# Output products directly behind the scores of each slot, and small orders in slots 0 to 4 and 28

**Profile.** The page is one execution under the profiler, slowest core; times in us unless marked ns, Lnnn a source line. Parts: engine busy times, 40 slices in busy tenths (PEclk is TensorE's granted clock), DMA queues, the critical chain, the costliest instruction groups (busy, mean ns, idle before and its releaser), DMA issues.

```text
span 277.7 us, 5363 instructions
## 1 busy us (share of the span) xinstructions
PE 260.8 (94%) x2040; PEld 248.1 (89%) x2040; DVE 223.2 (80%) x405; ACT 151.9 (55%) x226; POOL 145.5 (52%) x98
## 2 busy tenths in 40 slices
PE   8988798989999999999999999999999979999991
PEld 8957587978999999999999999999999979999980
DVE  2887979599996788988858799899898778547983
ACT  4587854965482765664735355746353453424662
POOL 1588775994854525518445355194454334222651
PEclk9999999999999999999999999999999999999996
DMA  6962340107300010000000000000000000100012
GB/s 230 318 217 87 107 152 9 41 0 234 108 0 2 0 40 1 2 0 2 1 0 2 1 2 0 4 0 2 0 0 2 0 2 0 41 0 2 1 38 76
DMA packets 9032, 11.99 MB, mean 43 GB/s; under 512 B 518, under 2 KB 6448, under 8 KB 9008
## 3 DMA queue, kind: packets, MB, share of 16 engines
q1 hardware_dynamic: 8864, 11.53, 12.9%
q10 hardware_dynamic: 144, 0.13, 0.1%
HBM read 10.61 MB, written 1.05 MB: 42 GB/s over the span
## 4 chain that ended last, share of the span: by engine, by line
PE 66%; DVE 8%; POOL 4%; issue 3%; ACT 2%; POOLq 0%; DVEq 0%; ACTq 0%
PE ps L532 14%; PE ps L407 12%; PE ps L498 8%; PE ps L500 8%; PE ps L479 6%; PE ps L568 5%; PE ps L517 4%; PE ps L437 3%; PE ps L597 2%; PE ps L504 2%; POOL by_sin L1393 2%; DVE qf L994 1%; ACT x_all L841 1%; DVE kft L994 1%; POOL q_lo L1398 1%
## 5 line engine op out<-in xcount | busy, mean ns | idle before, releaser
L1398 POOL TENSOR_TENSOR q_lo<-qf,q_hi 128x512 fp32r<-128x512 f32 x31 | 46.8, 1510 | 37.1 <-ACT q_hi L705 37.1
L1393 POOL TENSOR_TENSOR by_sin<-by_sin,cos_sin 128x1024 f32<-128x1024 f32 x18 | 46.0, 2556 | 34.2 <-ACT by_sin L705 34.2
L705 ACT ACTIVATE by_sin<-ps 64x1024 f32<-64x1024 f32 (+1 forms) x40 | 39.1, 978 | 28.2 <-PE ps L407 27.8
L407 PE MATMUL ps<-xc_lo,w_hi 128*128 128x256 f32 x144 | 41.0, 285 | 3.9 <-DVE by_cos L976 1.5
L500 PE MATMUL ps<-state,qf 128*128 128x129 f32 x224 | 43.3, 275 | 0.0
L407 PE MATMUL ps<-xc_hi,w_hi 128*128 128x256 f32 x144 | 40.6, 282 | 0.0
L407 PE MATMUL ps<-xc_hi,w_lo 128*128 128x256 f32 x144 | 40.6, 282 | 0.0
L532 PE MATMUL ps<-wo_hi,at_lo 128*128 128x256 f32 x124 | 35.3, 285 | 0.4 <-DVE at_lo L1083 0.4
L1419 POOL TENSOR_TENSOR w_hi<-by_cos,w_hi 114x256 fp32r<-114x256 f32 (+1 forms) x23 | 16.7, 738 | 35.9 <-ACT w_hi L705 35.8
L976 DVE TENSOR_TENSOR by_cos<-ps,cos_sin 128x1024 f32<-128x1024 f32 x18 | 22.0, 1221 | 16.8 <-ACT by_sin L705 16.7
L532 PE MATMUL ps<-wo_lo,at_hi 128*128 128x256 f32 x124 | 34.8, 281 | 0.0
(11 more groups left out here) (135 smaller groups left out, 689.7 us busy)
## 6 DMA issues: line engine op xcount, KB each, us to landing
raw_ffn<-wo_t SPq DMA_DIRECT2D x4, 512.0 KB, 4.1
raw_ffn<-wq_t SPq DMA_DIRECT2D x3, 512.0 KB, 10.0
raw_ffn<-w_t SPq DMA_DIRECT2D x2, 682.0 KB, 4.9
xt<-x_t SPq DMA_DIRECT2D x4, 256.0 KB, 5.5
cos_sin<-tables SPq DMA_DIRECT2D x4, 256.0 KB, 3.8
x_all<-x_seq SPq DMA_DIRECT2D x1, 1024.0 KB, 6.4
out<-x_all SPq DMA_DIRECT2D x7, 128.0 KB, 1.7
raw_ffn<-w_t SPq DMA_DIRECT2D x1, 570.0 KB
```

The lines of the kernel that those rows point to most:

```text
L407: last = nc.tensor.matmul(dst[:, h, :], wp[:, k, h * P:(h + 1) * P], xp[:, k, :], start=(k == 0 and m == 0), stop=(k == KT - 1 and m == 2))
L705: return nc.scalar.activation(out_ap, in_ap, ACT.Copy)
L1393: nc.gpsimd.tensor_tensor(by_sin[u % 2][:, :, :], by_sin[u % 2][:, :, :], sin, ALU.mult).then_inc(g_sin, 1)
L1398: nc.gpsimd.tensor_tensor(q_lo[n % 2][:, :, :], qf[(GROUPS * pair + g) % 2][:, :, c * P:(c + 1) * P], q_hi[n % 2][:, :, :].bitcast(F32), A ...
```

**Starting point.**

- median of 3 runs (lowest, highest): 279.17 us (279.02, 279.81)
- profiled execution: 279.45 us, span 277.7 us
- TensorE busy: 260.8 us, 94% of the span
- VectorE busy: 223.2 us, 80%
- ScalarE / GpSimd busy: 151.9 us, 55% / 145.5 us, 52%
- TensorE busy in the first 80 us: 71.3 us, idle 8.7 us
- chain that ended last: TensorE 66%, VectorE 8%, GpSimd 4%

**Reference program.**

```python
q = rope(x @ Wq.T); k = rope(x @ Wk.T); v = x @ Wv.T       # 16 / 4 / 4 heads of 128
qf, kf = elu(q) + 1, elu(k) + 1
# scan over tokens s:
state = state + kf[s][:, None] * v[s][None, :]; z = z + kf[s]
out[s] = (qf[s] @ state) / (qf[s] @ z + 1e-6)
x = layernorm(x + out @ Wo.T)
g = silu(x @ w1q.T) * (x @ w3q.T)                          # w1q, w3q, w2q: ternary times a scale, 682 hidden
x = layernorm(x + g @ w2q.T)
```

**Change tried.** On TensorE the output products of slot n-2 move ahead of the slot's items. The raw value projection of chunk 2 moves from slot 2 to slot 1. In slot 28 the turn of the attention of slot 27 moves behind the attention. On ScalarE the split of x for pair 1 stands earlier in slot 2, and on VectorE a few operations of slots 0, 2 and 4 are put in another order.

```diff
--- before.py
+++ after.py
@@ -612,7 +612,9 @@
                         turn_k(1, ps[:, 7, :])
                         project(3, 0)
                         project(3, 1)
-                elif j == 1 and pair:
+                elif n == 1:
+                    project_v_raw(2)
+                elif j == 1:
                     project(unit(pair, 4), 0)
                     project(unit(pair, 4), 1)
                 elif j == 2 and more:
@@ -622,7 +624,6 @@
                     else:
                         project(4, 0)
                         project(4, 1)
-                        project_v_raw(2)
                 elif j == 3 and more:
                     if pair == 0:
                         project(nxt, 0)
@@ -645,9 +646,9 @@
             def slot(n):
                 pair, j = divmod(n, 8)
                 scores(n)
-                items(n)
                 if n >= 2:
                     out_project(n - 2)
+                items(n)
                 if j == 3 and pair == 1:
                     pe.wait_ge(a_v, 5)
                     pe.wait_ge(a_abs, 3)
@@ -663,9 +664,12 @@
                         turn_x1(pair - 1, misc_ps)
                 if j in (6, 7) and pair + 1 < PAIRS:
                     turn_k(2 * pair + j - 4, misc_ps)
-                if n:
+
+                if n and n != 28:
                     turn_attn(n - 1)
                 attend(n)
+                if n == 28:
+                    turn_attn(n - 1)
 
             pe.wait_ge(v_ones, 1)
             for _ in range(WARM_UP):
@@ -864,6 +868,8 @@
                     swap_halves(unit(pair, 3))
                 if j == 0 and pair:
                     copy_v(2 * pair + 1)
+                if n == 2:
+                    split_x(1)
                 if (n == 2) if pair == 0 else (j == 1):
                     swap_halves(unit(pair, 4))
                 if j == 2 and more:
@@ -877,7 +883,6 @@
                 if n == 1:
                     split_weight(6)
                 if n == 2:
-                    split_x(1)
                     split_weight(7)
                 if n == 3:
                     split_weight(8)
@@ -1222,6 +1227,8 @@
                         feature(unit(pair, 2))
                         times_cos(unit(pair, 3))
                     else:
+                        times_cos(2)
+                        first_k_low(1)
                         rotated(2)
                 if j == 1:
                     if pair == 0:
@@ -1258,10 +1265,12 @@
                         make_scales()
                 if j == 4:
                     feature(unit(pair, 4))
-                    if more:
+                    if more and pair:
                         rotated(nxt)
                     if more:
                         times_cos(nxt + 1)
+                    if pair == 0:
+                        rotated(nxt)
                 if j == 5:
                     if more:
                         feature(nxt)
@@ -1330,8 +1339,6 @@
             first_q_low()
             first_rotated(1, 1)
             first_feature(1, 1)
-            times_cos(2)
-            first_k_low(1)
             dve.wait_ge(s_const, 16)
             for n in range(SLOTS):
                 slot(n)
```

**Predicted.** The prediction took TensorE to bound the stretch touched most, 80 to 110 us. It set 14 us lost in new waits for at_lo against 3 us won, giving 290.5 us, with 281 to 299 as the range.

**After the run.** The kernel now needs 17.2% more time.

| | before | changed |
|---|---|---|
| median of the runs | 279.22 us | 326.81 us |
| lowest, highest | 279.02, 279.81 | 326.39, 328.99 |
| span of the profiled execution | 277.7 us | 325.1 us |
| TensorE busy / idle in the span | 260.8 / 16.9 us | 278.3 / 46.8 us |
| mean granted clock of TensorE | 0.992 | 0.940 |

The ratio is 1.172, with a 95% interval of 1.166 to 1.177: the change costs 47.6 us. The span grew by 47.4 us, and that splits into 29.9 us more idle time and 17.5 us more busy time of TensorE, which had the same number of instructions.

What follows compares the result with a forecast made beforehand.

Steps and rivals of the forecast that it cites:

- TensorE, full from 80 to 110 us: The stretch the change touches most: TensorE busy for all of 30 us, with no idle time to pay for waits.
- The wait of slot 10: Slot 10: the output products wait for at_lo, about 3.6 us, a wait that is new.
- 6.8 less 3.1: Slots 9 and 10: at_lo ends 6.8 us after the swap began; scores end 3.1 us after the projection.
- the last pair: Gates of the last pair: estimated loss of 3 us.
- The small orders and slot 28: Reorderings in slots 0 to 4 may give 2 us, the covered x1t_lo wait in slot 28 0.7; together about 3.
- slots 2 and 4 of each of pairs 1 to 3: Same at_lo chain as slot 10; 2 to 3 us each for five more, about 11 us lost.
- overlap: Across the estimated waits: some of the loss overlaps, leaving 14 us lost in sum.
- The way to the other side: VectorE and ScalarE run ahead, waits for at_lo shrink below 1 us in all: 276.5 us; chance of faster 0.10.

Runs made afterwards that it cites:

- the small orders alone: Changed kernel with the output products put back behind each slot's items, leaving only the reorderings of slots 0 to 4 and slot 28: 275.95 us, ratio 0.9886.

**Why the prediction had the direction but missed the size.**

**The main cause.** The output products of slot n-2, put ahead of the projections of slot n, must wait for at_lo, the low part of their input. VectorE runs its list in order and makes at_lo behind work that waits for ScalarE to swap the halves of the projection of slot n-1, so at_lo comes late, and TensorE, which was busy for 94% of the span before, stands still. With this move alone the kernel took 327.6 us, with the rest of the change alone 275.95 us, against 279.3 us before. TensorE had one wait of 0.4 us for at_lo before and had 22, of 35.9 us in total, in the changed kernel. Behind the five longest and two shorter ones it ran at half clock for a while. Filling the five with matmuls that change nothing brought back 11.0 us in one run, and 5.0 us in another that fell to half clock in two further places.

**What was right.** Forecast: slower, because at_lo stands in VectorE's list behind work that waits for the projection of the slot before, and TensorE, full from 80 to 110 us, can't pay for the wait. That is the mechanism. The wait of slot 10 was put at 3.6 us (its own terms, 6.8 less 3.1, give 3.7) and measured 3.71. The waits in slots 27 and 29 to 31, where the last pair's FFN work and gates stand, were put at 3 us and came to 2.6 (0.32 + 1.36 + 0.51 + 0.44). The small orders and slot 28 were to win 3 us and win 3.3 us when they stand alone, though only 0.8 us on top of the move.

**Where the sum failed.** The forecast of 290.5 us was 14 us of loss less 3 of gain, with a range up to 299; 326.8 us were measured. The step that failed is the count of the losses, in two places.

- The waits. The forecast named slots 2 and 4 of each of pairs 1 to 3 (10, 12, 18, 20, 26 and 28 of the kernel), at 14.6 us, with 3 us more for the last pair, and took off 3.6 us for overlap. Five of those six waited, 17.2 us in all (3.71 + 4.01 + 2.23 + 3.47 + 3.79), so there was no such saving. Left out were slots 2 to 7 of the kernel, where at_lo stands behind the same chain: 10.9 us (0.71 + 2.67 + 2.23 + 4.00 + 1.31), just where the forecast saw only a gain. Slot 25 added 2.0 us and seven slots of 0.4 to 0.5 us another 3.2. With the 2.6 us of the last pair that is 35.9 us in place of about 14. Other waits of TensorE fell by some 5.6 us, hence 29.9 us more idle time.
- The clock. The forecast had no term for it, though it forecast a wait of 3.6 us. TensorE's busy time grew by 17.5 us at an unchanged count of instructions. With the five long waits filled, 11.0 us came back. An estimate from the clock in the trace gives 12 us for these five and 3.5 us more for two stretches of about 3 us at half clock, behind the waits of 2.23 us in slot 18 and 2.02 us in slot 25. The rest of the growth wasn't isolated. Part may be the ends of matmuls that no successor overlaps at each wait (with the move in 19 slots only, and full clock, busy time was still 4.4 us longer than with the small orders alone).

The growth in idle time alone, 29.9 us on 279.2, would have given about 309 us, above the range already; the longer busy time, most of it from the clock, added the rest.

**The way to the other side.** The forecast's rival was that VectorE, relieved by the first waits, would run ahead and the waits would shrink. They didn't. The trace fits a simple reason: VectorE has little to run ahead with, since its next input is the projection that TensorE makes only after the wait. VectorE's own waits for the swapped halves grew from 16.7 to 49.1 us. The two engines waited for one another in turn.

**A slot's cost is not its own.** With the move in the 11 slots that had waited 1.3 us or more the kernel took 300.4 us, with the move in the other 19 it took 296.6 us, each from 275.95 us: 24.4 and 20.6 us, together 45.0 of the move's 50.9. The 19 looked almost free in the changed kernel's trace, and were not: slot 13, which had waited 0.4 us, waited 2.5 us once slot 12 was put back, since the items of slot 12 no longer lay between the two output products. The other way round, slot 10 waited 2.3 us instead of 3.7 once slot 9 was put back, as the projection of slot 9 then came 1.4 us sooner.

**What stays open.** Making at_lo ahead of the chain in 13 slots cut the waits for it to 12.7 us, but the kernel still took 316.4 us: VectorE then waited 30.2 us for at_hi, the high part that ScalarE makes, and TensorE waited elsewhere. Whether some order of VectorE and ScalarE would make the move pay was not tried further.

**What to carry to other kernels.**

Where one engine is full and the others feed it in a loop (project, rotate, feature, score), the work that depends on nothing recent is the filler behind the producer; in this kernel it paid to keep the consumers of old data behind the slot's projections. Before moving a consumer forward, take the time of its input in every slot, not in the worst one, and compare it with the new start: here 30 moves of 1.4 us gave 36 us of waits. Then add the clock: here waits of 3.5 us and more always brought a stretch at half clock, and waits of 1.7 to 2.9 us often did. Last, don't read a slot as free from a trace in which its neighbours are moved too.

**What the runs showed of the hardware.**

TensorE's granted clock fell to 0.50 also behind waits much shorter than the five long ones: in the changed kernel behind those of 2.23 us (slot 18) and 2.02 us (slot 25), and with at_lo made ahead of the chain behind five waits of 1.74 to 2.22 us. One of these is the wait of slot 10. Timeline of TensorE there, and the windows:

```profile
104.25 0.35 PE L533 MATMUL ps<-wo_hi,at_lo 128*128 128x256 f32 x1 [2.00 <-DVE raw L1097]
...
105.41 0.41 PE L533 MATMUL ps<-wo_lo,at_hi 128*128 128x256 f32 x1
```

```profile
104.00:106.00 2.00, 1.75 (x11) 1.77 (x12) 1.97 (x4) 0.00 (x0) 1.95 (x2) 0.77 0.00 0
106.00:108.00 2.00, 2.00 (x8) 1.61 (x7) 1.97 (x7) 0.00 (x0) 0.00 (x0) 0.50 0.00 0
```

The products go on for 0.8 us at full speed after the wait and then slow down, while TensorE is working. Other waits of that length left the clock alone: that of 2.67 us in slot 3 was followed by full clock in the changed kernel and by half clock in one run of the kernel with filled waits, and with the move in 19 slots only, waits of 2.52 and 2.61 us were followed by full clock. So in the traces here every unfilled wait of 3.47 us and more was followed by half clock, and waits of 1.7 to 2.9 us were in some places and not in others.
